# Four projections of a token-mixing stage from float16 halves, on one core

## The diff under test

The four weights and their inputs become pairs of float16 tiles, high half and low half, and each product of a projection becomes three float16 products (`split_pairs`). The weights, scaled by 32, are rounded by ScalarE and their low halves formed by VectorE, once. Per batch, ScalarE rounds the four inputs; VectorE forms the low half of the key's input, GpSimd those of the value's, recept's and gate's. `lerp4` and the gate's halves share the tiles of `lerp0` and of the value's halves, the raw weights are loaded into `y0`, `y1`, `dx1` and `xn1`, and the order of the first two interpolations is swapped.

```diff
@@ -165,7 +165,7 @@
     with ExitStack() as ctx:
         ph = Phase(nc, ctx, "mix")
-        W = {n: ph.sb(n, [P, C, E]) for n in ("Wr", "Wk", "Wv", "Wg")}
+        W = {n: Halves(ph.sb(n + "h", [P, C, E], F16), ph.sb(n + "l", [P, C, E], F16)) for n in ("Wk", "Wv", "Wr", "Wg")}
         w1 = ph.sb("w1", [P, C, 160])
         w2 = ph.sb("w2", [P, E])
         w2g = ph.sb("w2g", [32, E])
@@ -177,7 +177,12 @@
         x, dx, y = ([ph.sb(f"{n}{i}", [P, C, T]) for i in range(2)] for n in ("x", "dx", "y"))
         xn = [ph.sb(f"xn{i}", [P, C, T + 1]) for i in range(2)]
         u, sq = ph.sb("u", [P, C, T]), ph.sb("sq", [P, C, T])
-        lerp = [ph.sb(f"lerp{i}", [P, C, T]) for i in range(5)]
+        lerp = [ph.sb(f"lerp{i}", [P, C, T]) for i in range(4)]
+        lerp.append(lerp[0])
+        half = [Halves(ph.sb(f"half{i}h", [P, C, T], F16), ph.sb(f"half{i}l", [P, C, T], F16)) if i in (0, 2, 3) else None
+                for i in range(4)]
+        half.append(half[2])
+        raw = {"Wk": y[0][:], "Wv": y[1][:], "Wr": dx[1][:], "Wg": xn[1][:, :, 0:E]}
         mean, rstd = ph.sb("mean", [P, T]), ph.sb("rstd", [P, T])
         th, thg, dh_ = ph.sb("th", [P, T]), ph.sb("thg", [32, T]), ph.sb("dh", [64, T])
         plane = [ph.sb(f"plane{i}", [P, S2]) for i in range(2)]
@@ -189,7 +194,9 @@
         xloaded, stored, ploaded = ([ph.sem(f"{n}{i}") for i in range(2)] for n in ("xloaded", "stored", "ploaded"))
         centred, squared, totalled, shifted, mixed, decayed, reduced, marked, made, flagged = (
             ph.sem(n) for n in ("centred", "squared", "totalled", "shifted", "mixed", "decayed", "reduced", "marked", "made", "flagged"))
-        ORDER = (1, 0, 2, 3, 4)
+        whigh, wlow, keyround, keyhalf, round234, half234 = (
+            ph.sem(n) for n in ("whigh", "wlow", "keyround", "keyhalf", "round234", "half234"))
+        ORDER = (0, 1, 2, 3, 4)
         OUTS = {"key": (0, "s_k", "Wk"), "decay2": (1, "s_w", None), "value": (2, "s_v", "Wv"), "recept": (3, "s_r", "Wr"),
                 "gate": (4, "s_g", "Wg")}
         PLANES = B * C
@@ -256,10 +263,10 @@
                 load_weight("w2", w2g[:], w["maa_w2"][P:P + 32, :])
                 load_weight("dw", dw1[:], chunked(w["decay_w1"]))
                 load_weight("dw", dw2[:], w["decay_w2"])
-                load_weight("Wk", W["Wk"][:], chunked(w["Wk0"]))
+                load_weight("Wk", raw["Wk"], chunked(w["Wk0"]))
                 load_x(1)
                 for n in ("Wv", "Wr", "Wg"):
-                    load_weight(n, W[n][:], chunked(w[n + "0"]))
+                    load_weight(n, raw[n], chunked(w[n + "0"]))
                 load_plane(0)
                 load_plane(1)
                 planes = 2
@@ -323,7 +330,7 @@
                     elif what == "decay1":
                         if b == 0:
                             pe.wait_ge(wloaded["dw"], 32)
-                        pe.wait_ge(mixed, 5 * b + 1)
+                        pe.wait_ge(mixed, 5 * b + 2)
                         group([(dw1[:, c, :], lerp[1][:, c, :]) for c in range(C)], m=64)
                     elif what == "decay2":
                         pe.wait_ge(drained, ends[b, "decay1"])
@@ -335,14 +342,30 @@
                     else:
                         i, _, weight = OUTS[what]
                         if b == 0:
-                            pe.wait_ge(wloaded[weight], 16)
-                        pe.wait_ge(mixed, 5 * b + ORDER.index(i) + 1)
+                            pe.wait_ge(wlow, list(W).index(weight) + 1)
+                        if i == 0:
+                            pe.wait_ge(keyhalf, b + 1)
+                        else:
+                            pe.wait_ge(half234, 3 * b + i - 1)
                         for o in part:
-                            group([(W[weight][:, c, o * P:(o + 1) * P], lerp[i][:, c, :]) for c in range(C)])
+                            group(split_pairs([(W[weight][:, c, o * P:(o + 1) * P], half[i][:, c, :]) for c in range(C)]))
             @block.scalar
             def _(act):
                 drain = Drains(nc, act, psum, product, drained)
+
+                def weight_high(n):
+                    act.wait_ge(wloaded[n], 16)
+                    nc.scalar.activation(W[n].hi[:], raw[n], ACT.Identity, scale=WSCALE).then_inc(whigh, 1)
+
+                def lerp_high(b, i):
+                    act.wait_ge(mixed, 5 * b + ORDER.index(i) + 1)
+                    if i == 4:
+                        act.wait_ge(product, ends[b, "value"])
+                    elif b:
+                        act.wait_ge(product, ends[b - 1, {0: "key", 2: "gate", 3: "recept"}[i]])
+                    nc.scalar.activation(half[i].hi[:], lerp[i][:], ACT.Identity).then_inc(round234 if i else keyround, 1)
+
                 act.wait_ge(small, 16 * 6)
                 for b, what, part in order():
                     if what == "mean":
@@ -358,18 +381,25 @@
                     elif what == "lora":
                         if b:
                             act.wait_ge(product, ends[b - 1, "mix4"])
+                        else:
+                            for n in W:
+                                weight_high(n)
                         drain(th[:], ACT.Tanh)
                         drain(thg[:], ACT.Tanh, m=32)
                     elif what in ("mix10", "mix23"):
                         pair = (1, 0) if what == "mix10" else (2, 3)
-                        if b:
-                            act.wait_ge(product, max(ends[b - 1, n] for n in (("decay1", "key") if what == "mix10" else ("value", "recept"))))
+                        if b and what == "mix10":
+                            act.wait_ge(product, ends[b - 1, "decay1"])
+                            act.wait_ge(half234, 3 * b)
+                        elif b:
+                            act.wait_ge(half234, 3 * b - 1)
+                        if what == "mix23":
+                            lerp_high(b, 0)
                         for c in range(C):
                             for i in pair:
                                 drain(lerp[i][:, c, :], ACT.Identity, bias=stack[:, i, c:c + 1])
                     elif what == "mix4":
-                        if b:
-                            act.wait_ge(product, ends[b - 1, "gate"])
+                        act.wait_ge(keyhalf, b + 1)
                         for c in part:
                             drain(lerp[4][:, c, :], ACT.Identity, bias=stack[:, 4, c:c + 1])
                     elif what == "decay1":
@@ -380,6 +410,8 @@
                         n = out_index(b, what)
                         if n >= 2 and part.start == 0:
                             act.wait_ge(stored[n % 2], 16 * (n // 2))
+                        elif n == 1:
+                            act.wait_ge(wlow, 2)
                         dst = y[n % 2]
                         if what == "decay2":
                             for o in part:
@@ -388,11 +420,25 @@
                             nc.scalar.activation(dst[:], dst[:], ACT.Exp, scale=-1.0).then_inc(decayed, 1)
                         else:
                             for o in part:
-                                drain(dst[:, o, :], ACT.Silu if what == "gate" else ACT.Identity)
+                                drain(dst[:, o, :], ACT.Silu if what == "gate" else ACT.Identity, scale=1.0 / WSCALE)
+                                for i in {("key", 0): (2,), ("key", C - 1): (3,), ("recept", 2): (4,)}.get((what, o), ()):
+                                    lerp_high(b, i)
+
+            @block.gpsimd
+            def _(pool):
+                for b in range(B):
+                    for i in (2, 3, 4):
+                        pool.wait_ge(round234, 3 * b + i - 1)
+                        nc.gpsimd.tensor_tensor(half[i].lo[:], lerp[i][:], half[i].hi[:], ALU.subtract).then_inc(half234, 1)
             @block.vector
             def _(dve):
                 link = Chain(dve, step)
+
+                def weight_low(n):
+                    dve.wait_ge(whigh, list(W).index(n) + 1)
+                    nc.vector.scalar_tensor_tensor(W[n].lo[:], raw[n], WSCALE, W[n].hi[:], ALU.mult, ALU.subtract).then_inc(wlow, 1)
+
                 dve.wait_ge(small, 16 * 6)
                 planes = 0
@@ -416,6 +462,8 @@
                         dve.wait_ge(squared, b + 1)
                         if b >= 2:
                             dve.wait_ge(mixed, 5 * (b - 1))
+                        elif b:
+                            dve.wait_ge(wlow, 4)
                         link(nc.vector.tensor_copy(xnb[:, :, 0], prev[:, b, :]))
                         link(nc.vector.reciprocal(rstd[:], rstd[:]))
                         link(nc.vector.tensor_tensor(xb[:], xb[:], bc(rstd[:], C), ALU.mult))
@@ -431,8 +479,16 @@
                             link(ins) if c < C - 1 else ins.then_inc(shifted, 1)
                     elif what in ("mix10", "mix23", "mix4"):
                         dve.wait_ge(drained, ends[b, what])
```

(10 more changed lines are left out.)

## What the kernel has to compute

```python
xn = _ln(x, ln1_w, ln1_b)
sx = _token_shift(xn, state[:, i1])
xxx = jnp.tanh((xn + sx * maa_x) @ maa_w1).reshape(b, l, 5, 1, EXTRA_MAA)
xxx = jnp.matmul(xxx, maa_w2).reshape(b, l, 5, E)
x5 = xn[:, :, None] + sx[:, :, None] * (maa_stack + xxx)
w = jnp.exp(-jnp.exp(time_decay + jnp.tanh(x5[:, :, 1] @ decay_w1) @ decay_w2))
r = (x5[:, :, 3] @ Wr.T).reshape(b, l, H, S)
k = (x5[:, :, 0] @ Wk.T).reshape(b, l, H, S)
v = (x5[:, :, 2] @ Wv.T).reshape(b, l, H, S)
g = jax.nn.silu(x5[:, :, 4] @ Wg.T)
# ... a scan over r, k, v, w; the rest of this layer; three more layers
```

## Baseline

| | |
|---|---|
| time, median of 3 runs | 5390.73 us (5383.15 to 5391.22) |
| time of the profiled execution | 5388.99 us |
| span of the profiled execution | 5387.2 us |
| busy, whole span | PE 4900.7 us, DVE 3663.5, ACT 2863.8, POOL 1945.1 |
| busy from 188 to 266 us (78 us) | PE 78.00 us, DVE 55.53, ACT 30.99, POOL 0.00 |
| granted clock of PE from 188 to 266 us | 1.00 |
| last float32 product of the stage begins | 394.6 us |

### Profiler output for the unedited kernel

How to read it: one execution, slowest core, us unless ns; L and a number is a source line. 1 busy time by engine, 2 the same in 40 slices (tenths; PEclk the granted TensorE clock), 3 DMA queues, 4 the chain that set the end, 5 groups by cost and what they waited for, 6 DMA issues and landing times. The chain is left out here.

```text
span 5387.2 us, 74684 instructions
## 1 busy us (share of the span) xinstructions
PE 4900.7 (91%) x28562; PEld 1738.7 (32%) x28562; DVE 3663.5 (68%) x4647; ACT 2863.8 (53%) x5370; POOL 1945.1 (36%) x900
## 2 busy tenths in 40 slices
PE   6997999999598799997999999997899999996899
PEld 2432334434233233332322222222343333331344
DVE  5658898988444577772499999994367777771431
ACT  2433443444222266665288888886225666665432
POOL 0006566665000277886000000000007888886000
PEclk9997999999799799999999999998899999998999
DMA  2334333333211333321311111111424323221200
GB/s 98 121 113 124 106 97 103 101 105 94 92 55 39 77 69 79 75 56 53 121 33 35 33 32 32 34 33 56 122 71 98 71 60 79 58 50 69 70 24 16
DMA packets 466031, 384.00 MB, mean 71 GB/s; under 512 B 174511, under 2 KB 363796, under 8 KB 465512
## 3 DMA queue, kind: packets, MB, share of 16 engines
q1 hardware_dynamic: 465664, 379.13, 25.9%
HBM read 242.83 MB, written 135.14 MB: 70 GB/s over the span
## 5 line engine op out<-in xcount | busy, mean ns | idle before, releaser
L2721 DVE TENSOR_REDUCE att_part<-att_scores 128x2 f32<-128x802 f32 x1024 | 953.1, 986 | 106.0 <-PE att_scores L2560 94.0
L2694 ACT ACTIVATE att_prob<-att_lower 128x512 f32<-128x512 f32 (+1 forms) x1664 | 882.9, 596 | 124.8 <-PE att_lower L2574 103.8
L3490 DVE TENSOR_REDUCE att_part<-att_scores 128x1 f32<-128x423 f32 x1280 | 675.8, 590 | 241.6 <-PE att_scores L3221 241.4
L1292 POOL TENSOR_TENSOR scan_z<-scan_r,scan_states 128x512 f32<-128x512 f32 x256 | 450.5, 1764 | 776.5 <-DVE scan_states L1368 770.8
L3434 ACT ACTIVATE att_prob<-att_lower 128x512 f32<-128x512 f32 (+1 forms) x1088 | 563.4, 602 | 243.9 <-PE att_lower L3233 242.1
L3474 POOL TENSOR_TENSOR att_acc<-att_acc,att_prob 128x1024 f32<-128x1024 f32 (+2 forms) x240 | 671.5, 2798 | 51.7 <-ACT att_prob L3434 22.6
L2297 DVE TENSOR_REDUCE att_part<-att_scores 128x1 f32<-128x401 f32 x1024 | 515.4, 567 | 162.5 <-PE att_scores L2111 162.4
L2589 PE MATMUL att_lower<-att_prob,att_v 128*32 128x256 f32 (+1 forms) x6144 | 520.9, 411 | 19.7 <-issue 19.7
L2236 ACT ACTIVATE att_prob<-att_scores 128x512 f32<-128x512 f32 (+1 forms) x832 | 430.8, 601 | 195.8 <-PE att_scores L2123 195.7
L2277 POOL TENSOR_TENSOR att_acc<-att_acc,att_prob 128x1024 f32<-128x1024 f32 (+2 forms) x176 | 450.2, 2558 | 69.0 <-ACT att_prob L2236 56.0
L2708 POOL TENSOR_TENSOR att_out<-att_sums_sb,att_spread 128x512 f32<-128x512 f32 x32 | 40.7, 1273 | 1161.6 <-DMA att_spread<-recips 1161.6
(11 more groups left out here) (350 smaller groups left out, 7636.5 us busy)
## 6 DMA issues: line engine op xcount, KB each, us to landing
v<-scan_val SPq DMA_DIRECT2D x96, 256.0 KB, 2.3
att_v<-v SPq DMA_DIRECT2D x32, 768.0 KB
att_spread<-recips SPq DMA_DIRECT2D x64, 256.0 KB
mix_plane<-in_mask SPq DMA_DIRECT2D x16, 800.5 KB, 6.5
att_k<-k1hi SPq DMA_DIRECT2D x32, 400.2 KB
att_k<-k3hi SPq DMA_DIRECT2D x32, 400.2 KB
scan_x<-in_ctx_t SPq DMA_DIRECT2D x12, 1024.0 KB, 5.7
o<-att_out SPq DMA_DIRECT2D x32, 256.0 KB, 2.0
```

What stands on the lines that cost most here:

```text
L1292: nc.gpsimd.tensor_tensor(Z[n % ZR][:], src["r"][n // HS % 2][:], S[n % SR][:, 0:T], ALU.mult).then_inc(zdone, 1)
L2694: nc.scalar.activation(prob[g % NP][0:kw(kt), h, :], scores2[0:kw(kt), n % RING2, :], ACT.Exp).then_inc(exped, 1)
L2721: nc.vector.reduce_max(part[q % 2][:, :, ec, piece], scores1[:, bank["unit", p], :, 0:PIECE], AX.X).then_inc(reduced, 1)
L3490: nc.vector.reduce_max(part[q % 2][:, hc, piece:piece + 1], scores1[:, bank["piece", p], 0:PIECE], AX.X).then_inc(reduced, 1)
```

## Timing with the edit

The kernel needs nearly the same time, 0.16% less.

The kernel after takes 5381.41 us (median of 20 runs, 5368.41 to 5390.03), the kernel before 5389.85 us (20 runs, 5381.94 to 5400.38). The ratio is 0.9984, 95% interval 0.9977 to 0.9991: 8.4 us or 0.16% faster.

The account below looks back on a forecast made before the run. TensorE was taken to bound the first stage. Of at most 54 us saved, stalls left 16 us; with 4 to 8 us for the clock, 12 us came off 5390.7 us: 5379 us, range 5366 to 5393 us.

Parts of the forecast that it names:

- The price of a product: Each projection on TensorE: 48 float16 products at 0.216 us each, so 10.4 us in place of about 13.8 us.
- The gaps: TensorE's new waits for slower helper engines in the first stage: 9 us of stalls against 13.4 us saved per batch.
- about 2 us before lora: Recept ends at 15 us, but the lora products wait for VectorE's layer norm until about 17 us.
- 4.4 us before the gate: Gate waits for lerp4, rounding and GpSimd's subtraction, starting at about 28 us, 4.4 us after the lora products end.
- 1.4 us before decay1: Decay1 now follows the second interpolation, which adds a wait of 1.4 us.
- 2 us before std: Next batch's std product waits about 2 us, since rounding recept's input pushes back the mean drain.
- the 4.5 us read from its nearest row: GpSimd's subtraction ahead of the gate, with its time taken from the nearest profile row: 4.5 us.
- The clock: Slower TensorE products behind the new gaps before the gate: 4 to 8 us of the gain go again.
- 4.4 us less the clock behind its gate: Gain forecast per batch in three batches: about 4.4 us, before any clock loss behind the gate's gap.
- The stage's first part: The first batch was to gain 1 us, as the later decay1 eats most of its saving.
- the way to 5399 us: GpSimd's subtraction takes 8 us beside busy VectorE, gaps cost twice, four batches lose about 2 us each; slower: chance 0.09.

## Afterwards

### Why the prediction was right in its sum, and which term was too small

The prediction was 5379 us, range 5366 to 5393 us; measured were 5381.4 us. The direction was right; at 0.16% faster, the result lies within the 0.2% that had been given 0.38, not beyond it, which had been given 0.53.

**The main cause.** The change takes about 54 us of TensorE work away and gives back about 45 us, because the projections must wait for their split inputs and then run at half clock. With the float16 products kept but the splitting of their inputs left out, the kernel took 5338.8 us, 51.7 us under before; with it, 5381.4 us. So the splitting costs 42.6 us. The timelines show its two parts. New gaps of TensorE: 24.9 us from the first batch's gate on, and decay1 of the first batch waits 8.10 us, where it waited 3.57 us: together 29.4 us. Products slowed by half clock: an estimate, from each slow phase's length less its length at full clock, is 23 us after and 8 us before, so about 15 us more. That leaves 54 - 29.4 - 15, or about 10 us; the stage's measured gain is 9.2 us.

**The price of a product: right.** A projection was to go from 13.8 to 10.4 us. Its products start 0.216 us apart, 48 of them in 10.4 us.

**The gaps: right in place, too large in the sum.** It had counted 9 us of stalls a batch: about 2 us before lora, 4.4 us before the gate, 1.4 us before decay1, 2 us before std (these four come to nearly 10 us, a slip of the sum). In one steady batch the trace has 1.76, 3.36, 2.58 and 1.25 us, 8.95 us in all; in the stretches on either side of it 7.2 and 4.6 us. Over the stage the prediction left 16 of 54 us, so it counted 38 us of stalls; 29.4 us came. GpSimd's subtraction took 4.07 us, near the 4.5 us read from its nearest row. That it is a real link of the chain was shown by leaving the gate's low half out: the kernel took 5358.3 us, 23.1 us less, and the batches' waits for VectorE did not grow.

**The clock: the term that was too small.** The prediction gave it 4 to 8 us, from gaps before the gate alone, and by taking 12 us off it used the low end, 4 us. In the traces it comes to about 15 us. Behind the gates it was 4.9 us, as forecast. But decay1 has a gap too, and paid most: 6.66, 6.12 and 6.60 us in place of 3.65 us, 8.4 us more in three batches. With idle products in the gaps and every wait kept, the kernel took 5370.8 us, 10.6 us less. The step that failed was to ask what a gap does to the products behind it at one place only. So the steady batch with all four gaps took 82.49 us against 82.72 us, a gain of 0.2 us and not of 4.4 us less the clock behind its gate.

**What offset it, partly by luck.** Stalls and clock together were put at 42 us (38 and 4) and came to about 44 us (29.4 and 15): about 9 us too much in the one and 11 us too little in the other cancel. The two are linked, as slowed products can fill time that would have been a wait. The stage's first part gained 2.35 us, not 1 us, and two later batches 2.9 and 2.8 us, because half clock falls unevenly: before, recept of the first batch already had 2.8 us of it (after 1.7 us). In one batch of the kernel after, the recept products were slowed while the lora products had to wait for VectorE anyway, so that their slowness cost nothing. So 5379 us lies nearer to the measured 5381.4 us than its terms do to theirs.

**What the prediction did not see.** GpSimd and VectorE hold each other up. The prediction named a GpSimd that becomes slow beside VectorE as the way to 5399 us; in the traces, it is more often VectorE that is held, and the subtraction never took more than 5.91 us. In the kernel after, an addition of the first batch took 5.09 us in place of 1.22 us:

```profile
89.57 2.28 DVE L440 SCALAR_TENSOR_TENSOR mix_Wgl<-mix_xn,mix_Wgh 128x2048 f16<-128x2048 f32 x1
91.78 5.09 DVE L446 TENSOR_TENSOR mix_sq<-mix_x 128x1024 f32<-128x1024 f32 x1
```

while GpSimd's subtraction, which had begun during the first of these, took 1.5 us longer than its usual 4.07 us and ended at 95.78 us:

```profile
90.21 5.57 POOL L432 TENSOR_TENSOR mix_half2l<-mix_lerp,mix_half2h 128x2048 f16<-128x2048 f32 x1 [89.76 <-ACT mix_half2h L367]
```

Here it cost no time, since TensorE was still busy with the key. With the gaps filled, GpSimd began 0.5 us before VectorE's longer instruction, VectorE was held twice (6.16 us for 2.28, 4.57 us for 0.69), and the mean product waited 3.55 us. With these two subtractions of the first batch on VectorE, nothing was held there and the kernel took 5376.6 us; whether this is faster than 5381.4 us, the intervals leave open. Putting decay's interpolation first again, which should have started the key earlier, made it 5388.1 us, as it moved VectorE's two-input instructions under GpSimd's; with the two subtractions of the first batch on VectorE as well, it was 5383.6 us.

**Still open.** The stage gained 9.2 us in the traces, the profiled spans differ by 7.3 us; where the 1.9 us between them went is not known. How many executions of the kernel after have a mean product that waits, as with the gaps filled, is not known, as only one has a trace. About 4 us of the gain by filled gaps lie outside the stage.

### What to carry to other kernels

When a change makes the bounding engine's work shorter and adds steps on other engines ahead of it, walk one batch instruction by instruction: the gain is the work saved less every gap that opens, and each gap is charged again for the slow products behind it. Before trusting a kernel that is bound by such a chain, fill its gaps with idle products or leave one added step out; here these were worth 10.6 us and 23.1 us, more than the change's own 8.4 us. When work goes to GpSimd, look at which VectorE instructions will run beside it: those with two tensor inputs are held, reductions are not.

### What the runs showed of the hardware

TensorE's clock fell to its lower level (1.2 of 2.4 GHz) behind gaps of only 2.6 us: behind the second batch's gap before decay1 the granted clock was 0.50 from 160.20 to 166.00 us. Such a gap does not always do it: with the gate's low half left out, the last decay1 kept its 3.65 us behind a gap of 2.58 us. And once in the kernel after the clock fell behind no gap: after the std product of the second batch and the mix4 products, which use 32 of 128 rows, the recept products start at half rate.

```profile
113.64 1.45 PE L75 MATMUL mix_psum<-mix_thg,mix_w2g 32*128 32x512 f32 x3
115.02 0.61 PE L75 MATMUL mix_psum<-mix_half3h,mix_Wrh 128*128 128x512 f16 x1
115.42 0.63 PE L75 MATMUL mix_psum<-mix_half3l,mix_Wrh 128*128 128x512 f16 x1
```

So a gap is not the only thing that comes before a fall. The Trainium skill, "TensorE: Matmul & The Clock Gate", section "What's actually happening", says that "the default state is throttled, and activity releases the throttle"; the trace agrees, and so does the run in which idle products in the gaps kept decay1 at 3.65 us.

A VectorE instruction with two tensor inputs that starts during a GpSimd subtraction runs only when that has ended. Started within 0.1 us of it, it took 6.18 us for 2.29 us, 5.08 us for 1.22 us or 4.57 us for 0.69 us, 3.9 us more beside a subtraction of about 4.1 us. Started later it is held for the rest, as in the second batch of the kernel after (GpSimd, then VectorE):

```profile
172.06 4.07 POOL L432 TENSOR_TENSOR mix_half2l<-mix_lerp,mix_half2h 128x2048 f16<-128x2048 f32 x1 [34.20 <-ACT mix_half2h L367]
```

```profile
174.72 2.50 DVE L446 TENSOR_TENSOR mix_sq<-mix_x 128x1024 f32<-128x1024 f32 x1
```

The other way round, a GpSimd subtraction that starts during such a VectorE instruction took 5.57 us in the kernel after and 5.91 us with decay's interpolation first, in place of 4.07 us. Reductions with one input kept their 1.81 us. The Trainium skill, "SBUF — State Buffer", section "Who interferes with whom", says that a DVE instruction (DVE is VectorE) with two SBUF inputs contends with a GpSimd instruction that reads SBUF, and that the contention is an exclusive lock; the traces agree in both directions.
